# One-layer vision transformer with routed experts: paired query and key products, an earlier bias row, moved scores and other counts of idle turns

## The diff under test

Queries and keys come in pairs, a query chunk and the key chunk of the same heads. The four first passes of both are issued, each into its own bank, and then the fifth passes of both, each of 64 rows: the query's on rows 0 to 63 and the key's on rows 64 to 127. For this the key's weights lie with the low part in the upper half of partitions and the high part in the lower, they are loaded by DMAs of their own, rounded and split by instructions of their own, and the tokens' low part is written to both halves. The fifth pass of the values has 64 rows too, alone. The row of biases is loaded ahead of the projection weights and the image tiles. The scores of a block's fifth unit come behind the first tile of tokens of the next block. In the last block 20 idle turns in place of 10 stand ahead of the ranks, and 34 in place of 39 ahead of the first gathered slot.

```diff
--- before.py
+++ after.py
@@ -74,12 +74,19 @@
     return a[:, 0:2 * HD].rearrange("p (w c) -> p w c", w=2)[:, :, slice(0, 2 * P) if i == 0 else slice(2 * P, HD)]
 
 
+def by_half(a, i):
+
+    if i == 2:
+        return [(0, piece(a, i))]
+    return [(m, piece(a, i)[:, m, :]) for m in range(2)]
+
+
 ACC = [0, 1, 2, 3]
 SIDE_BANKS, TR_BANK, SMALL_BANK = (4, 5), 6, 7
 IDS_BANK, TOTALS_BANK, MORE_BANK, FX_BANKS, Y_BANKS = 4, 5, 6, (7, 4), (5, 6)
 
 
-QK = [("q", 0), ("k", 0), ("q", 1), ("k", 1)] + [("q", c) for c in range(2, PAIRS)] + [("k", c) for c in range(2, PAIRS)]
+QK = [(w, c) for c in range(PAIRS) for w in ("q", "k")]
 W2_PIECES = [slice(0, 3), slice(3, 5), slice(5, 7), slice(7, EXPERTS)]
 W1_FIRST = 6
 HELD = 12 * PER_IMAGE
@@ -116,7 +123,7 @@
     u, n, o, qk = UNITS[b][0], NT * (b + 1), GROUPS[b], queries(b + 1)
     return ([("tok", n), ("tok", n + 1), ("at", u), ("tok", n + 2), ("xt", n), ("at", u + 1), ("xt", n + 1),
              ("at", u + 2), ("o", o[0]), ("xt", n + 2), ("at", u + 3), ("at", u + 4), ("o", o[1])]
-            + qk[0:2] + [("gt", o[0])] + qk[2:3] + [("o", t) for t in o[2:]] + qk[3:5] + [("gt", o[1])] + qk[5:8]
+            + qk[0:2] + [("gt", o[0])] + qk[2:4] + [("o", t) for t in o[2:]] + qk[4:6] + [("gt", o[1])] + qk[6:8]
             + [("gt", t) for t in o[2:]] + qk[8:])
 
 
@@ -235,7 +242,6 @@
             "p (t k n) -> p t k n", t=NT, k=KX)
         h = sb("h", [TT, H_SLOTS, D])
         xn_hi = sb("xn_hi", [P, 2, BT], F32R)
-        xnB_lo = xnB_lo2[0:DB, :]
         xnA_hi, xnB = xn_hi[:, 0, :], xn_hi[:, 1, :]
         qT = sb("qT", [P, PAIRS, HELD])
         kTf = sb("kT", [P, PAIRS * HELD + P_SLOTS * WIDTH])
@@ -401,14 +407,16 @@
         def _(sp):
             sp.sem_inc(rows_sent, 16)
             sp.dma_start(wr_br[:, :], reps).then_inc(wp_here[0], 16)
+            sp.dma_start(bp[:, :], b_proj).then_inc(br_here, 16)
             for i in range(2):
                 sp.dma_start(wp[:, i, :, :], w_proj[:, i, :, :]).then_inc(wp_here[i], 16)
             for t in range(NT):
                 sp.dma_start(xb[:, t, :, :], xT[t]).then_inc(x_here, 16)
-            sp.dma_start(bp[:, :], b_proj).then_inc(br_here, 16)
             for i in range(WQ_PIECES):
                 sp.dma_start(piece(wqA_in, i), piece(w_qkv[0:DA, :], i)).then_inc(wq_here[i], 16)
-                sp.dma_start(piece(wqB_in[0:DB, :], i), piece(w_qkv[DA:D, :], i)).then_inc(wq_here[i], 16)
+                for (m, to), (_, part) in zip(by_half(wqB_in, i), by_half(w_qkv[DA:D, :], i)):
+                    rows_ = slice(DB * m, DB * (m + 1))
+                    sp.dma_start(to[rows_], part).then_inc(wq_here[i], 16)
             sp.dma_start(wo[:, :, :], w_out).then_inc(wo_here, 16)
             sp.dma_start(gwA[:, :], gate_w[0:DA, :]).then_inc(wo_here, 16)
             sp.dma_start(gwB[0:DB, :], gate_w[DA:D, :]).then_inc(wo_here, 16)
@@ -499,21 +507,23 @@
                 taken(pe, product("o", t))
                 turn(product("gt", t), rows, t - GROUPS[block_of(t)][0], 0)
 
-            def split_product(dst, parts):
+            def product_of(dst, parts, stop=True):
 
                 for i, (lhsT, rhs) in enumerate(parts):
-                    mm = pe.matmul(dst, lhsT, rhs, start=(i == 0), stop=(i == len(parts) - 1))
+                    mm = pe.matmul(dst, lhsT, rhs, start=(i == 0), stop=(stop and i == len(parts) - 1))
                 return mm
 
-            def heads(which, c, b):
-
-                slot = product(which, c, b)
-                dst = into(slot)
-                col = (0 if which == "q" else HD) + c * P
-                cs = slice(col, col + P)
-                split_product(dst[:, 0:BT], [
-                    (wqA_hi[:, cs], xnA_hi), (wqA_hi[:, cs], xnA_lo), (wqA_lo[:, cs], xnA_hi),
-                    (wqB[:, cs], xnB), (wqB[:, cs], xnB_lo2)]).then_inc(full[slot[0]], 1)
+            def heads(pair):
+
+                made = []
+                for m, (which, c, b) in enumerate(pair):
+                    slot, col = product(which, c, b), (0 if which == "q" else HD) + c * P
+                    dst, cs, rows_ = into(slot)[:, 0:BT], slice(col, col + P), slice(DB * m, DB * (m + 1))
+                    product_of(dst, [(wqA_hi[:, cs], xnA_hi), (wqA_hi[:, cs], xnA_lo), (wqA_lo[:, cs], xnA_hi),
+                                     (wqB[:, cs], xnB)], stop=False)
+                    made.append((slot, dst, wqB[rows_, cs], xnB_lo2[rows_, :]))
+                for slot, dst, lhsT, rhs in made:
+                    pe.matmul(dst, lhsT, rhs, start=False, stop=True).then_inc(full[slot[0]], 1)
 
             def values(t, f):
 
@@ -521,10 +531,10 @@
                 dst = into(slot)
                 col, at = 2 * HD + f * (HD // 2), t % NT * TT
                 cs, toks = slice(col, col + HD // 2), slice(at, at + TT)
-                split_product(dst[0:TT, 0:HD // 2], [
+                product_of(dst[0:TT, 0:HD // 2], [
                     (xnA_hi[:, toks], wqA_hi[:, cs]), (xnA_lo[:, toks], wqA_hi[:, cs]),
                     (xnA_hi[:, toks], wqA_lo[:, cs]), (xnB[:, toks], wqB[:, cs]),
-                    (xnB_lo2[:, toks], wqB[:, cs])]).then_inc(full[slot[0]], 1)
+                    (xnB_lo2[0:DB, toks], wqB[0:DB, cs])]).then_inc(full[slot[0]], 1)
 
             def scores(u):
 
@@ -670,11 +680,11 @@
             pe.wait_ge(wq_hi_ready, 2)
             pe.wait_ge(wq_split, 2)
             all_taken(pe, [("xt", t) for t in range(NT)])
-            for n, key in enumerate(QK):
+            for n in range(0, len(QK), 2):
                 if n == QK_FIRST:
                     pe.wait_ge(wq_hi_ready, 4)
                     pe.wait_ge(wq_split, 4)
-                heads(*key, 0)
+                heads(queries(0)[n:n + 2])
 
             def values_and_scores(b):
 
@@ -696,17 +706,17 @@
                 turn_probs(u)
                 scores(u + 3)
                 values(t + 2, 1)
+
+            def middle_block(b):
+
+                u, n, rows_of = UNITS[b][0], NT * (b + 1), GROUPS[b]
+
+                def products(c0, c1):
+                    for n in range(c0, c1, 2):
+                        heads(queries(b + 1)[n:n + 2])
+
+                tokens(n)
                 scores(u + 4)
-
-            def middle_block(b):
-
-                u, n, rows_of = UNITS[b][0], NT * (b + 1), GROUPS[b]
-
-                def products(c0, c1):
-                    for key in queries(b + 1)[c0:c1]:
-                        heads(*key)
-
-                tokens(n)
                 tokens(n + 1)
                 turn_probs(u + 1)
                 attend(u)
@@ -728,17 +738,17 @@
                 pe.wait_ge(xnB_ready, n + NT)
                 products(0, 2)
                 turn_rows(rows_of[0])
-                products(2, 3)
+                products(2, 4)
                 for t in rows_of[2:]:
                     project(t)
-                products(3, 5)
+                products(4, 6)
                 turn_rows(rows_of[1])
-                products(5, 8)
+                products(6, 8)
                 for t in rows_of[2:]:
                     turn_rows(t)
-                products(8, 11)
+                products(8, 10)
                 gate(b, 0, len(rows_of), True)
-                products(11, 12)
+                products(10, 12)
 
             def last_block(b):
 
@@ -781,7 +791,7 @@
                 turn_rows(r + 3)
                 gate(b, 2, 3, True)
                 gate(b, 3, 4, True)
-                keep_clock(10, TR_BANK)
+                keep_clock(20, TR_BANK)
                 ranks(b)
 
             values_and_scores(0)
@@ -802,7 +812,7 @@
             first_lists(KNOWN, TILES)
             pe.wait_ge(w1_here, 32)
             pe.wait_ge(w2_here, 16 * (len(W2_PIECES) - 1))
-            keep_clock(39, TR_BANK)
+            keep_clock(34, TR_BANK)
 
             def more_lists():
 
@@ -892,15 +902,22 @@
                     complete(act, slot)
                     act.copy(bias[:, :], acc(slot[0])[0:TT, 0:D]).then_inc(free[slot[0]], 1)
 
+            def all_here(i):
+
+                act.wait_ge(wq_here[i], 32 if i == 2 else 48)
+
             def round_wqA(i):
 
-                act.wait_ge(wq_here[i], 32)
+                all_here(i)
                 act.copy(piece(wqA_hi, i), piece(wqA_in, i)).then_inc(wq_hi_ready, 1)
 
             def round_wqB(i):
 
-                act.wait_ge(wq_here[i], 32)
-                act.copy(piece(wqB[0:DB, :], i), piece(wqB_in[0:DB, :], i)).then_inc(wq_hi_ready, 1)
+                all_here(i)
+                for (m, hi), (_, part) in zip(by_half(wqB, i), by_half(wqB_in, i)):
+                    rows_ = slice(DB * m, DB * (m + 1))
+                    cp = act.copy(hi[rows_], part[rows_])
+                cp.then_inc(wq_hi_ready, 1)
 
             for i in range(2):
                 round_wqA(i)
@@ -1001,7 +1018,6 @@
                 exponentials(u + 2)
                 take_v(t + 2, 1)
                 exponentials(u + 3)
```

(27 more changed lines are left out.)

## The computation

```python
# tokens: 16 x 16 patches, five mixtures of the three channels, summed
out = jnp.einsum('rbnp,rep->bne', y, W_proj) + b_proj.sum(axis=0)
# attention, on layernorm(h)
qkv = x @ W_qkv.T
logits = jnp.einsum('bhtd,bhsd->bhts', q, k) / SCALE      # SCALE = 1/8
att = jax.nn.softmax(logits, axis=-1)
o = jnp.einsum('bhts,bhsd->bhtd', att, v)
return cat @ W_out.T                                        # added to h
# experts, on layernorm(h)
gates = jax.nn.softmax(xt @ gate_w + gate_b, axis=-1)
expert_idx = jnp.argmax(gates, axis=-1)
for e in range(n_experts):
    h = jax.nn.gelu(xt @ w1[e] + b1[e], approximate=False)
    y = h @ w2[e] + b2[e]
    out = jnp.where((expert_idx == e)[:, None], y, out)     # added to h
```

## The kernel as it stood

| what | before |
|---|---|
| median of 3 runs | 250.87 us (249.75 to 251.32) |
| profiled execution, its own time | 250.38 us |
| its span in the trace | 248.7 us |
| TensorE busy | 234.3 us (94%), 3271 matmuls |
| VectorE, ScalarE, GpSimd busy | 119.3, 118.8, 53.2 us |
| chain that ended last | TensorE 83%, VectorE 8%, DMA 2%, issue 2% |
| mean granted TensorE clock | 0.984 |

### One profiled run, no edit

The page is one execution under the profiler, slowest core; times in us unless marked ns, Lnnn a source line. Parts: engine busy times, 40 slices in busy tenths (PEclk is TensorE's granted clock), DMA queues, the critical chain, the costliest instruction groups (busy, mean ns, idle before and its releaser), DMA issues.

```text
span 248.7 us, 7816 instructions
## 1 busy us (share of the span) xinstructions
PE 234.3 (94%) x3271; PEld 217.6 (88%) x3271; DVE 119.3 (48%) x364; ACT 118.8 (48%) x318; POOL 53.2 (21%) x84
## 2 busy tenths in 40 slices
PE   7898998999999899999999999999999999999990
PEld 6798996998998788899978889899999999999980
DVE  2787329863204986333389942673332422423310
ACT  2765756166364526634437543402432665755320
POOL 8210000121100012113000011143234435434131
PEclk9999999999999999999999999769999999999998
DMA  6968944232090430502613523323021221221000
GB/s 200 345 186 300 420 175 127 69 94 101 14 336 3 106 89 5 193 1 85 218 38 97 146 116 96 127 60 103 15 75 53 62 79 44 61 70 44 4 0 0
DMA packets 9031, 27.10 MB, mean 109 GB/s; under 512 B 2205, under 2 KB 3897, under 8 KB 8356
## 3 DMA queue, kind: packets, MB, share of 16 engines
q1 hardware_dynamic: 6612, 21.68, 26.7%
q0 software_dynamic: 1840, 4.13, 6.0%
q10 hardware_dynamic: 544, 0.79, 0.9%
HBM read 20.40 MB, written 3.34 MB: 95 GB/s over the span
## 4 chain that ended last, share of the span: by engine, by line
PE 83%; DVE 8%; DMA 2%; issue 2%; ACT 1%; SPq 1%; POOL 0%; DVEq 0%; POOLq 0%
PE psum L505 17%; PE psum L859 13%; PE psum L831 9%; PE psum L577 8%; PE psum L837 6%; PE psum L551 6%; PE psum L564 5%; PE psum L481 5%; PE psum L633 3%; PE psum L537 3%; DMA bp<-b_proj 2%; DVE kT L1171 2%; DVE top L1170 2%; PE psum L661 2%; PE psum L820 2%
## 5 line engine op out<-in xcount | busy, mean ns | idle before, releaser
L859 PE MATMUL psum<-w2s,kT 128*128 128x192 f32 (+1 forms) x192 | 33.8, 327 | 0.0
L505 PE MATMUL psum<-xn_hi,wq_parts 128*128 128x384 f32 x108 | 31.8, 349 | 0.5 <-DVE w_r L1147 0.5
L859 PEld LDWEIGHTS psum<-w2s,kT 128*128 128x128 f32 x192 | 30.8, 190 | 0.1
L1517 POOL TENSOR_SCALAR veps<-mv 128x1 f32<-128x1 f32 x15 | 3.3, 221 | 123.3 <-DVE mv L1116 123.3
L1091 ACT ACTIVATE kT<-psum,w1s 128x128 f32<-128x128 f32 x48 | 13.2, 375 | 27.0 <-PE psum L837 27.0
L1541 POOL DMA_INDIRECT out<-oT,ids x16 | 16.2, 1010 | 42.9 <-DVE oT L1464 42.9
L505 PE MATMUL psum<-w_r,wq_parts 128*128 128x384 f32 x72 | 24.2, 337 | 0.0
L1091 ACT ACTIVATE kT<-psum,late 128x128 f32<-128x128 f32 x48 | 13.2, 375 | 16.7 <-PE psum L837 16.7
L1446 DVE COPY qT<-psum 128x128 f32<-128x128 f32 x16 | 4.7, 291 | 34.1 <-PE psum L821 34.1
L505 PEld LDWEIGHTS psum<-xn_hi,wq_parts 128*128 128x128 f32 x108 | 19.9, 188 | 0.8 <-ACT xn_hi L923 0.7
L577 PE MATMUL psum<-wo,oT 128*128 128x192 f32 x108 | 19.8, 333 | 0.0
(11 more groups left out here) (169 smaller groups left out, 462.0 us busy)
## 6 DMA issues: line engine op xcount, KB each, us to landing
w1s<-w_b SPq DMA_DIRECT2D x1, 3474.0 KB, 13.3
w1s<-xT SPq DMA_DIRECT2D x9, 384.0 KB, 4.3
late<-wq_in SPq DMA_DIRECT2D x24, 108.0 KB
w2s<-w SPq DMA_DIRECT2D x2, 1152.0 KB, 6.3
w2s<-w SPq DMA_DIRECT2D x1, 1728.0 KB, 7.7
w1s<-w_b SPq DMA_DIRECT2D x1, 1158.0 KB, 5.7
late<-w_proj SPq DMA_DIRECT2D x2, 480.0 KB, 4.1
b2s<-b SPq DMA_DIRECT2D x1, 768.0 KB, 14.7
```

The source lines that it names most:

```text
L505: mm = pe.matmul(dst, lhsT, rhs, start=(i == 0), stop=(i == len(parts) - 1))
L859: mm = pe.matmul(psum[:, Y_BANKS[j % 2], 0:D], hidT[j % 2][:, c * P:(c + 1) * P], w[:, :, c, :], start=(c == 0), stop=(c == FCH - 1))
```

## Measured

The kernel now needs 2.3% more time.

| what | before | changed |
|---|---|---|
| median of 10 runs each | 250.94 us (249.42 to 251.84) | 256.59 us (255.90 to 257.11) |
| ratio, 95% interval | | 1.0231 (1.0203 to 1.0259) |
| span of the profiled execution | 248.7 us | 255.4 us |
| TensorE busy, matmuls | 234.3 us, 3271 | 242.5 us, 3276 |
| chain: TensorE, VectorE | 83%, 8% | 87%, 5% |

The change made the kernel 2.3% slower, where 1.8% faster was forecast. TensorE has five instructions more, all of them idle turns, and is busy for 8.2 us longer.

What follows compares the result with a forecast made beforehand. TensorE, busy 94% of the span, was taken to bound the kernel almost everywhere. The terms 2.6 + 0.6 + 1.3 - 0.3 + 0.3 = 4.5 us took 250.87 to 246.4 us, range 244.0 to 249.4 us.

Steps and rivals of the forecast that it cites:

- Side-by-side halves save 2.6 us of TensorE's stream: Query and key passes: two 64-row fifth passes cost 1.1 to 1.3 full passes, saving 2.6 us over 18 pairs.
- The strongest way to the other side: Half-row passes run one behind the other, 20 turns at low clock (ten cost 2.3 us), waits refilled elsewhere: 251.5 us.
- The moved scores save 1.3 us: TensorE's waits at the scores, 2.6 us: about 1.6 us belong to two fifth ones, 1.3 us counted as saved.
- The bias row first saves 0.6 us: At the start, a 0.9 us TensorE wait ends; image tiles must still land, so 0.6 us counted as saved.
- The second copy of the low parts costs 0.3 us: Before the first query product, the third low-part subtraction, 0.29 us, gets a successor: 0.3 us lost.
- More turns ahead of the ranks gain 0.3 us: At the ranks, ten more turns may lift the clock earlier, ending the 34 sooner, limited by the gather: 0.3 us gained.

## Looking back

### Why the prediction was wrong

The main cause: the changed kernel puts passes of 64 rows (half passes), alone or two together, between passes of 128 rows (full ones), and TensorE's stream loses time at every such visit, 0.19 us on the way in (two half passes side by side take 0.37 us, one pass time is 0.175 us) and 0.20 us on the way out (the eight full passes behind a visit take 1.60 us, without one 1.40 us). With all fifth passes of queries, keys and values put back to 128 rows, and everything else of the change kept, the kernel took 249.78 us in place of 256.59 us (before: 251.07 us on that chip, ratio 0.9932, interval 0.9889 to 0.9975). With the values alone put back it took 254.12 us, with the pairs alone 252.80 us.

The forecast was 4.5 us less; the profiled execution got 6.7 us longer. By its stages, next to those of the kernel before and of the one with all fifth passes at full height, that is about 3.5 us for the query and key pairs, 3.2 us for the values, 1.5 us for a fall of the clock and 0.8 us at the start, less 1.6 us for the moved scores and 0.7 us at the ranks.

- *Side-by-side halves save 2.6 us of TensorE's stream.* This was the wrong step. Its price was taken from the expert stage, where 12 half-row passes follow one another in 0.87 us against 1.34 us for 12 full ones, and carried over as a ratio: two halves for 1.1 to 1.3 full passes. But the price is a fixed one per visit: there it is paid once for twelve passes, here for two. Eight full and two half passes take 1.60 + 0.37 us; ten full ones take 1.40 + 0.35 us. So the two halves cost, with what they delay, 3.3 pass times of 0.175 us, and a pair among full passes lost 0.22 us where 0.14 us was to be saved. Over all 18 pairs the stages show 3.5 us lost (1.25 and 1.12 us in the first two blocks, about 1.1 us in the third without the low clock). The halves do run side by side: two more of them behind the first two cost 0.18 us. That gain is there, 0.17 us a pair, and the visit takes 0.39 us.
- *The value products were not in the sum at all.* Their fifth pass went to 64 rows as well, with no partner, so it has the price and no gain: between other value products five passes took 1.28 us in place of 0.87 us, and with the scores beside them, which have 64 rows in any case, two products took 2.54 us in place of 1.94 us. Of an estimated 18 x 0.30 = 5.4 us a part fell into waits for the softmax: against the kernel with both kinds at full height the values and scores of the first two blocks lost 1.4 and 1.3 us, the third block 0.3 to 0.6 us, and with the values alone put back 2.5 us came back at the median.
- *The price could have been read ahead*, in the stage it was borrowed from. In the kernel before, the twelve full passes that come directly behind half-row ones take 1.53 us in the chain of waits, and the later ones, behind other full passes, 1.34 us:

```profile
171.39 0.87 PE psum L837 x12
172.26 1.53 PE psum L831 x12
...
176.99 1.34 PE psum L831 x12
```

  That is the way out, 0.19 us. The way in is inside the 0.87 us: twelve halves, two at a time, would take half of 1.34 us, 0.67 us by that estimate, and 0.20 us more is there. The gate agrees. Its products have 8 columns and alternate between 128 and 64 rows, two passes each, and the chain moves on by 0.32 us with each change:

```profile
120.51 0.32 PE psum L590 x2
120.82 0.32 PE psum L589 x2
```

  Neither 8 columns nor two weight loads fill 0.32 us, since two full passes of 128 columns, with their loads, take 0.22 us in the expert stage.
- *The strongest way to the other side* was put as half-row passes one behind the other, with 251.5 us. The side was right, the mechanism not: they overlap, and the loss is larger. (Its 251.5 us comes out only if the 0.6 and 1.3 us saved at the waits are kept: 250.87 + 2.3 + 0.3 - 1.9. With those waits refilled, as it says, the sum is 253.5 us.)
- *The moved scores save 1.3 us.* About right. With the fifth passes at full height, from the first value pass to the next block's first query pass took 30.94 and 30.28 us, before 31.70 and 31.08 us: 1.6 us saved, as much as the waits at the scores fell by, from 2.6 to 1.0 us. The move was not run by itself.
- *The bias row first saves 0.6 us.* The wait for the row, 0.9 us, went, but TensorE now waited for the projection weights behind it (0.2 to 0.4 us in the profiles) and for the image tiles (0.3 to 2.5 us where it waited). The first query pass came at 22.07 us with full fifth passes, before at 22.05 us, with the longer wait for the low parts in it; in the changed kernel's own profile it came at 22.84 us. No net gain is shown.
- *The second copy of the low parts costs 0.3 us.* About right: that wait grew from 0.5 to 0.9 us.
- *More turns ahead of the ranks gain 0.3 us.* A little better: from the first of these turns to the first expert pass took 10.8 us in place of 11.5 us, the granted clock being 1.00 from 166 to 176 us in the changed kernel; before it was 0.57 from 158 to 166 us. Behind the shortened last turns TensorE waited 1.0 us for the gather, the limit that the forecast had named. In another kernel with the same 20 turns, that with only the values put back, the clock stood at 0.79 from 158 to 166 us, and the stage took 12.2 us. So the turns don't secure it.
- *A fall of the clock that no term held.* In the changed kernel's profile the granted clock averaged 0.64 from 126.4 to 131.2 us. One pair took 2.98 us there for 1.97 and one value product 1.74 us for 1.27: 1.5 us. Before, the same work ran at 1.00. The kernel with only the values put back fell in the same place (0.80 from 125 to 132 us), the two with full pairs did not; but with the half passes of the pairs issued twice the clock held too, in the one execution there is. So whether the 64-row passes bring it about is open.

The Trainium skill, page "TensorEngine Tiling (Array Packing)", section "Key Properties", says that a change of tiling mode, not just of the tile, drains TensorE. The traces agree: a visit of two 64-row passes of 384 columns cost 0.39 us beyond the one pass time they fill, a visit of one 0.41 us. How much of it is a drain, and how much the weight load that doesn't run ahead, was not separated: the trace shows that the load of the 64-row pass starts 0.25 us after the load before it ended, and the next full one again 0.19 us late.

### What to carry to other kernels

Half-height passes side by side pay only in runs long enough to spread the price of the visit: here two halves saved 0.17 us and the visit cost 0.39 us, so by an estimate from these numbers, for passes of 384 columns, at least three pairs of halves in a row are needed before anything is won. Two pairs in a row were run: 0.37 + 0.18 us and 0.20 us on the way out, against 0.70 us for four full passes. A lone half pass among full ones only loses (1.28 us against 0.87 us for a product of five passes). Where the operand can be filled, as here with the low part in both halves, keep the odd pass at full height. When the price of a pass is borrowed from another stage, look at what stands beside it there: a run of twelve hides a cost that a run of two shows in full.

### What the runs showed of the hardware

- Between passes of 128 and 64 rows the weight load no longer runs under the matmul before it (the loads stood idle 0.25 us on the way in and 0.19 us on the way out; among full passes they follow one another 0.18 us apart). TensorE loses about 0.4 us per visit: 0.41 us for one half pass, 0.39 us for two, and about 0.39 us, by estimate, for the twelve of the expert stage, of 128 columns (0.19 us on the way out, 0.20 us on the way in).
- The granted clock falls in other places when the schedule changes, which decides 1 to 2 us of a run: 0.57 from 158 to 166 us before the change, 0.64 from 126.4 to 131.2 us after it, and with both kinds of fifth passes at full height a mean of 0.995 or more in the runs of 247.96 to 248.77 us.
- At the start the 20 passes of the bias product took 3.49 us before and 4.50 us in the changed kernel's profile, which had waited 0.44 us ahead of them, though the granted clock reads 1.00 in both. With a wait of 0.33 us, in the kernel with the fifth passes of pairs and values put back to 128 rows, it was 3.54 us. The cause was not tried.
